# Query and key parts placed by transfers inside SBUF, two fronts between the first peaks, and matmuls of zeros in the first slots

### Which function is being tuned?

```python
x = x + tanh(g_xattn[0]) * _L0_xattn_ref(_layernorm(x), ctx_1024, ctx_1024, Wq, bq, Wk, bk, Wv, bv, Wo, bo)
x = x + tanh(g_ffn[0])   * _L0_ffn_ref(_layernorm(x), wg, W, b)
# in _L0_xattn_ref, for each batch and head:
scores = einsum('bhqd,bhkd->bhqk', Q, K) / sqrt(8)
attn   = softmax(scores)            # needs the maximum of each row of scores
out    = einsum('bhqk,bhkd->bhqd', attn, V) ; out = out @ Wo.T + bo
```

### What does the change do?

Each part goes straight from `parts` into the rows of the stack, by one transfer per product, 64 KB each, twelve to a batch. The rows of a stack are now ordered by dimension and then product, eight to a dimension, so that the 16 rows of one product are every eighth partition. Rows 6 and 7 of each eight hold zeros (queries) and the pair of ones (keys), brought by two more transfers from a tile `frame`; the peaks contract 62 rows and the scores 64, where it was 48 and 50. Three query parts of batch 0 are issued by ScalarE. The projection of batch 1 and the whole TensorE front of batch 2 move from ahead of the slots into slots -8 to -6, and batch 3's front moves to slots -2 to 3. The first six slots of peaks get one to three matmuls of zeros (512 columns, into a bank that is idle then). Some fills move to other engines or places.

```diff
+HROWS = GROUP - 2
+SROWS = GROUP
...
+ZEROS = {-8: 1, -7: 2, -6: 1, -5: 3, -4: 2, -3: 3}
...
+PLACED = {("project_qk", 1): -8, ("qk", 1): -8, ("part0", 1): -8, ("rest", 1): -8, ("part1", 1): -7, ("part2", 1): -7,
+          ("place0", 1): -7, ("place1", 1): -6, ("place2", 1): -5,
+          ("turn_xn", 2): -7, ("xnT", 2): -7, ("project_qk", 2): -6, ("qk", 2): -6,
+          ("part0", 2): -5, ("rest", 2): -5, ("part1", 2): -4, ("part2", 2): -4,
+          ("place0", 2): -4, ("place1", 2): -3, ("place2", 2): -2,
+          ("norm1", 3): -4, ("locate", 0): 17, ("kept", 0): 17}
-LATE = {3: -5, 4: -1, 5: 7, 6: 15, 7: 23}
+LATE = {3: -9, 4: -1, 5: 7, 6: 15, 7: 23}
...
+        q_places = ((0, 1, 2), (3, 4), (5,))
+        k_places = ((1, 3, 5), (2, 4), (0,))
+
+        def put(eng, batch, part, t, product):
+            eng.dma_start(stack[batch % STACKS][product::HD, t],
+                          parts[batch % 2][:, part, t, :]).then_inc(stack_in[batch % STACKS], DMA)
...
+            def frame_stack(i):
+                for product in (PARTS, PARTS + 1):
+                    sp.dma_start(stack[i][product::HD], frame[:]).then_inc(framed[i], DMA)
+
+            def put_part(batch, part):
+                wait(sp, (part0_ready, part1_ready, part2_ready)[part], batch)
                 wait(sp, st_mm, batch - STACKS, UNITS, UNITS)
+                for product in q_places[part]:
+                    put(sp, batch, part, 0, product)
+                for product in k_places[part]:
+                    put(sp, batch, part, 1, product)
...
+            sp.wait_ge(frame_set, 2)
+            frame_stack(0)
             for part in range(3):
-                store_first(part, 1)
-            for part in range(3):
-                store_first(part, 0)
-            load_first(1)
-            load_first(0)
+                put_first_keys(part)
+            for part in (1, 2):
+                put_first_queries(part)
+            frame_stack(1)
...
             first_q()
+            wait(act, part0_ready, 0)
+            for product in q_places[0]:
+                put(act, 0, 0, 0, product)
             copy_xn(1)
-            copy_qk(1)
-            copy_xn(2)
-            copy_qk(2)
...
-                        if s % 8 == 0:
-                            pe.wait_ge(stack_in[peak_batch % STACKS][s // 8], stack_landed(peak_batch))
+                        if s == 0:
+                            pe.wait_ge(stack_in[peak_batch % STACKS], stack_landed(peak_batch))
+                            if peak_batch < STACKS:
+                                pe.wait_ge(framed[peak_batch], 2 * DMA)
...
             turn_xn(1)
-            keep_busy(2)
-            project_qk(1)
-            keep_busy(2)
-            turn_xn(2)
-            keep_busy(2)
-            project_qk(2)
-            keep_busy(2)
+            keep_busy(4)
...
+                if slot in ZEROS:
+                    keep_busy(ZEROS[slot])
```

More of the change, by code:

```diff
@@ L23 @@
 PARTS = 6
-HROWS = PARTS * HD
-SROWS = HROWS + 2
 GROUP = P // 2
+HROWS = GROUP - 2
+SROWS = GROUP
 UNITS = 16
@@ L43 @@
 AT = dict(
-    statistics1=-28, norm1=-28, turn_xn=-26, xnT=-26, project_qk=-25, qk=-25,
-    part0=-24, rest=-24, part1=-23, part2=-22, store0=-23, store1=-22, store2=-21, load_stack=-19,
+    statistics1=-30, norm1=-29, turn_xn=-26, xnT=-26, project_qk=-25, qk=-25,
+    part0=-24, rest=-24, part1=-23, part2=-22, place0=-23, place1=-22, place2=-21,
     project_v=-5, place_v=-5,
@@ L78, in place @@
         return PLACED[work, batch]
-    return SLOTS * batch + AT[work] + (NEARER.get(batch, 0) if work in FRONT else 0)
+    return SLOTS * batch + AT[work]
 def due(slot, work):
@@ L104, in sem @@
             return es.enter_context(nc.semaphore(name))
-        qk_scr = [nc.dram_tensor(f"qk_scr{b}", (2, PARTS, HD, 2, PAIRS, SEQ), BF16, kind="Internal").ap()
-                  for b in range(NB)]
         mask_scr = [nc.dram_tensor(f"mask_scr{b}", (EXPERTS, SEQ), BF16, kind="Internal").ap() for b in range(NB)]
@@ L125, in build @@
         idle = sb("idle", [P, 512], BF16)
+        frame = sb("frame", [2 * HD, 2, PAIRS, SEQ], BF16)
         tg = sb("tg", [P, 2])
@@ L199, in build @@
         late_in = {b: sem(f"late_in{b}") for b in LATE}
-        idle_set, k0_mm, k0_ready, k0_split, k0_out = (
-            sem("idle_set"), sem("k0_mm"), sem("k0_ready"), sem("k0_split"), sem("k0_out"))
+        idle_set, k0_mm, k0_ready, k0_split = sem("idle_set"), sem("k0_mm"), sem("k0_ready"), sem("k0_split")
         wqk_in, wvo_in, we_in, pars_in, be_loaded = (
             sem("wqk_in"), sem("wvo_in"), sem("we_in"), sem("pars_in"), sem("be_loaded"))
-        parts_out = [sem("parts_out0"), sem("parts_out1")]
-        stack_in = [[sem(f"stack_in{i}_{half}") for half in range(2)] for i in range(STACKS)]
+        stack_in = [sem(f"stack_in{i}") for i in range(STACKS)]
+        frame_set, framed = sem("frame_set"), [sem(f"framed{i}") for i in range(STACKS)]
         max_in = [[sem(f"max_in{half}_{r}") for r in range(2)] for half in range(2)]
@@ L212, in build @@
         drawn, ident_ready, half_ready, const_ready = sem("drawn"), sem("ident_ready"), sem("half_ready"), sem("const_ready")
-        stack_ones, v_zero, v_ones, kept_zero = sem("stack_ones"), sem("v_zero"), sem("v_ones"), sem("kept_zero")
+        v_zero, v_ones, kept_zero = (
+            [sem(f"v_zero{i}") for i in range(3)], [sem(f"v_ones{i}") for i in range(3)], sem("kept_zero"))
         tg_ready, bias_mm, bias_ready, gbo_ready = sem("tg_ready"), sem("bias_mm"), sem("bias_ready"), sem("gbo_ready")
@@ L256, in wait @@
                 eng.wait_ge(s, count * unit)
-        def parts_landed(batch):
-            return (6 * (batch // 2 + 1) - (3 if batch % 2 == 0 else 0)) * DMA
         def stack_landed(batch):
-            return (2 * (batch // STACKS + 1) + (2 if batch % STACKS == 0 else 0)) * DMA
+            return 2 * PARTS * (batch // STACKS + 1) * DMA
+        q_places = ((0, 1, 2), (3, 4), (5,))
[3 more added lines that the diff above has]
+                          parts[batch % 2][:, part, t, :]).then_inc(stack_in[batch % STACKS], DMA)
         block = es.enter_context(nc.Block())
@@ L272, in _ @@
             sp.dma_start(x_sb[:, TILES:3 * TILES], x[:, TILES:3 * TILES]).then_inc(x_in[1], DMA)
[L274 to L302, removed]
@@ L304, in load_stack @@
-            def load_stack(batch):
-                sp.wait_ge(parts_out[batch % 2], parts_landed(batch))
-                wait(sp, st_mm, batch - STACKS, UNITS, UNITS)
[L307 to L314, removed]
+            def frame_stack(i):
+                for product in (PARTS, PARTS + 1):
+                    sp.dma_start(stack[i][product::HD], frame[:]).then_inc(framed[i], DMA)
@@ new lines, in put_part, with put_first_keys @@
+            def put_part(batch, part):
+                wait(sp, (part0_ready, part1_ready, part2_ready)[part], batch)
+                wait(sp, st_mm, batch - STACKS, UNITS, UNITS)
+                for product in q_places[part]:
+                    put(sp, batch, part, 0, product)
+                for product in k_places[part]:
+                    put(sp, batch, part, 1, product)
+            def put_first_keys(part):
+                sp.wait_ge(k0_split, (1, 3, 4)[part])
+                for product in k_places[part]:
+                    put(sp, 0, part, 1, product)
@@ L316, in load_quarter, with put_first_queries @@
+            def put_first_queries(part):
+                sp.wait_ge((part0_ready, part1_ready, part2_ready)[part], 1)
+                for product in q_places[part]:
+                    put(sp, 0, part, 0, product)
             def load_quarter(batch, q):
@@ L363, in _ @@
                 for part in range(3):
-                    b = due(slot, f"store{part}")
+                    b = due(slot, f"place{part}")
                     if b is not None and b > 0:
[L366 to L369, removed]
+                        put_part(b, part)
+                if slot in (-3, -1):
+                    frame_stack(2 if slot == -3 else 3)
                 b = due(slot, "store_mask")
@@ L403, in draw_first, with fill_frame, frame_last_values, zero_kept @@
                 nc.gpsimd.memset(minus_half[:], -0.5).then_inc(half_ready, 1)
-            def fill_ones(i):
-                nc.gpsimd.memset(stack[i][:, 1].bitcast(F32), TWO_ONES).then_inc(stack_ones, 1)
+            def fill_frame():
+                nc.gpsimd.memset(frame[:, 0], 0.0).then_inc(frame_set, 1)
+                nc.gpsimd.memset(frame[:, 1].bitcast(F32), TWO_ONES).then_inc(frame_set, 1)
+            def frame_last_values():
+                nc.gpsimd.memset(vaug[2][:], 0.0).then_inc(v_ones[2], 1)
+                pool.wait_ge(v_ones[2], 1)
+                ones_of = vaug[2][:].rearrange("z t (p r) c -> z (t p) (r c)", r=2)
+                for r in range(2):
+                    column = r * 32 + 2 * HD + r
+                    nc.gpsimd.memset(ones_of[:, :, column:column + 1], 1.0).then_inc(v_zero[2], 1)
```

(46 more changed lines are left out.)

### Where does the old version spend its time?

The page is one execution under the profiler, slowest core; times in us unless marked ns, Lnnn a source line. Parts: engine busy times, 40 slices in busy tenths (PEclk is TensorE's granted clock), DMA queues, the critical chain, the costliest instruction groups (busy, mean ns, idle before and its releaser), DMA issues. The chain is left out here.

```text
span 188.3 us, 4743 instructions
## 1 busy us (share of the span) xinstructions
PE 163.1 (87%) x1583; PEld 95.3 (51%) x1584; DVE 139.5 (74%) x372; ACT 103.7 (55%) x242; POOL 108.1 (57%) x212
## 2 busy tenths in 40 slices
PE   7977688878986978799989999999999999969960
PEld 2533113434543534366657666676665666736550
DVE  2889996696998489839886986997898762159593
ACT  2332045686965566756676666676776666521230
POOL 3499804075746484658669857429426642964740
PEclk9999555999998799969999999999999999999997
DMA  5566696205395617751554364213003001300002
GB/s 163 173 189 215 135 252 174 74 7 163 82 221 167 179 49 218 211 136 54 173 148 80 100 201 106 81 33 113 5 31 112 5 1 39 105 28 3 0 14 71
DMA packets 22295, 20.31 MB, mean 108 GB/s; under 512 B 2032, under 2 KB 17920, under 8 KB 22272
## 3 DMA queue, kind: packets, MB, share of 16 engines
q1 hardware_dynamic: 21368, 19.20, 37.1%
q10 hardware_dynamic: 904, 0.81, 1.4%
HBM read 12.51 MB, written 7.36 MB: 106 GB/s over the span
## 5 line engine op out<-in xcount | busy, mean ns | idle before, releaser
L860 DVE TENSOR_REDUCE negmax<-peak_ps 128x2 f32<-128x512 f32 x128 | 81.9, 683 | 20.2 <-PE peak_ps L1183 19.4
L679 ACT ACTIVATE probs<-st_ps 128x512 f32<-128x512 f32 x128 | 70.9, 593 | 31.7 <-PE st_ps L1193 31.5
L1183 PE MATMUL peak_ps<-stack 48*128 48x256 bf16 x256 | 45.6, 289 | 8.1 <-DVE negmax L860 7.0
L1193 PE MATMUL st_ps<-stack 50*128 50x256 bf16 x256 | 43.7, 283 | 0.0
L1234 PE MATMUL o_ps<-probs,vaug 128*32 128x256 f32 x512 | 36.4, 404 | 0.0
L1183 PEld LDWEIGHTS peak_ps<-stack 48*128 48x128 bf16 x256 | 18.0, 96 | 32.3 <-DVE negmax L860 18.2
L531 POOL TENSOR_TENSOR masked<-x2T,mask 128x512 f32<-128x512 f32 x24 | 27.5, 1161 | 0.2 <-DMA mask<-mask_scr 0.2
L1326 PE MATMUL y_ps<-weT,masked 128*128 128x128 f32 x176 | 24.0, 280 | 0.0
L1326 PEld LDWEIGHTS y_ps<-weT,masked 128*128 128x128 f32 x176 | 21.4, 192 | 1.7 <-issue 0.9
L1234 PEld LDWEIGHTS o_ps<-probs,vaug 128*32 128x32 f32 x512 | 13.7, 112 | 11.2 <-issue 4.5
L1193 PEld LDWEIGHTS st_ps<-stack 50*128 50x128 bf16 x256 | 18.1, 96 | 1.9 <-ACT probs L679 0.8
(11 more groups left out here) (168 smaller groups left out, 258.5 us busy)
## 6 DMA issues: line engine op xcount, KB each, us to landing
stack<-qk_scr SPq DMA_DIRECT2D x28, 192.0 KB, 4.0
qk_scr<-parts SPq DMA_DIRECT2D x16, 192.0 KB, 2.4
mask<-mask_scr SPq DMA_DIRECT2D x6, 512.0 KB, 3.8
qk_scr<-parts SPq DMA_DIRECT2D x16, 128.0 KB, 2.2
qk_scr<-parts SPq DMA_DIRECT2D x16, 64.0 KB, 1.6
x_sb<-in_x SPq DMA_DIRECT2D x6, 128.0 KB, 3.0
stack<-qk_scr SPq DMA_DIRECT2D x8, 96.0 KB, 2.4
out<-res SPq DMA_DIRECT2D x6, 128.0 KB, 2.0
```

The source lines that it names most:

```text
L679: nc.scalar.activation(probs[:, s], st_ps[s % 2][:], ACT.Exp, scale=SCALE).then_inc(exp_ready, 1)
L860: nc.vector.tensor_reduce(negmax[:, half, :, r, p], peak_ps[s % 2][:].rearrange("z (t k) -> z t k", t=TILES), axis=AX.X, op=ALU.max, negat ...
L1183: made = nc.tensor.matmul(peak_ps[s % 2][:, t * SEQ:(t + 1) * SEQ], stack[batch % STACKS][rows, 0, pair, t * P:(t + 1) * P], stack[batch % ...
L1193: made = nc.tensor.matmul(st_ps[s % 2][:, t * SEQ:(t + 1) * SEQ], stack[batch % STACKS][rows, 1, pair, t * P:(t + 1) * P], stack[batch % S ...
```

### How fast was the old version?

| | before |
|---|---|
| time, median of 3 runs | 191.44 us (190.47 to 191.54) |
| the profiled execution's own time | 190.01 us |
| its span | 188.3 us |
| mean granted TensorE clock | 0.94 |
| TensorE matmul busy (PE) | 163.1 us, 87% |
| VectorE busy (DVE) | 139.5 us, 74% |
| ScalarE busy (ACT) | 103.7 us, 55% |
| GpSimd busy (POOL) | 108.1 us, 57% |
| first peak, last peak start | 15.6 us, 149.8 us |
| chain that ended last, TensorE's share | 41% |

### What was expected?

It took VectorE to pace the peaks-alone slots after the first-peak wait, and TensorE to be the chain from the middle on. 191.4 - 2.3 - 1.2 + 0.5 gave about 188.4 us; predicted 188.3 us, range 185.0 to 191.3.

### Faster or slower?

| | before | after |
|---|---|---|
| time, median | 190.95 us (190.06 to 191.54) | 205.86 us (201.22 to 209.62) |
| the profiled execution's own time | 190.01 us | 201.22 us |
| its span | 188.3 us | 199.5 us |
| mean granted TensorE clock | 0.94 | 0.951 |
| TensorE matmul busy | 163.1 us | 163.7 us |

The kernel became slower: the ratio is 1.06, with a 95% interval of 1.047 to 1.073.

What follows compares the result with a forecast made beforehand.

Steps and rivals of the forecast that it cites:

- The earlier first peak: Start of the kernel: one hop instead of two brings the first peak from 15.61 to near 13.3 us, about 2.3 saved.
- The price of an issue: Batch 0's parts on SyncE's queue: at most 0.67 us each, six in 4.04, last issue ending between 11 and 12.5 us.
- What is won early should reach the end: From the middle on TensorE is the chain, so early savings should last to the end; no size of its own.
- The clock in the first slots: Peaks-alone slots: if twelve zero matmuls hold the clock, 1 to 1.5 us comes back in slot 0; 1.2 in the sum.
- Projections between peaks, 0.5 us: Projections of batches 1 and 2 between peaks, some 1.3 us of TensorE each, exceed the two banks' cover: 0.5 us lost.
- The way to the other side that was named: Zeros don't hold the clock; TensorE limits the six slots, some 5 us longer, about 194 us; slower was given 0.11.

### Why was the prediction wrong?

The forecast was 188.3 us, faster; measured were 205.86 us against 190.95. The main cause is SyncE's queue. Each batch now has twelve placing transfers (parts straight into the stack) that hold the queue some 0.64 us each, about 7.7 us in a row, and the small loads of row maxima that the scores wait for stand behind them in the same queue. Before, six stores (3.1 us) stood ahead of such a load and four loads behind it. In the profiled execution TensorE stood 5.1, 2.5 and 2.9 us at three such loads, and its lag behind the kernel before grew there from 0.3 to 11.6 us. With only these loads given to ScalarE's queue, and all 93 placing transfers left on SyncE, the time fell from 205.86 to 196.20 us, from 6.0% above the kernel before to 3.2%, and the lag hardly grew any more behind the first load of half maxima (6.5 us there, 6.7 at the end; what was lost ahead of it comes below). With the moved fronts put back and the zeros taken out in both kernels, giving these loads to ScalarE took the time from 205.70 us to 190.48 us, level with the kernel before (ratio 1.004, 0.9995 to 1.009).

- **The earlier first peak** (one hop for two, 2.3 us saved): the mechanism was right, the size somewhat large. The first peak moved from 15.6 to 13.9 us. It needs the moved fronts too: with the new transfers alone it started at 15.78 us, because TensorE's projections stood ahead of it.
- **The price of an issue** (at most 0.67 us, six in 4.04): it held, 0.64 us with the gap. But it was used for batch 0 alone. This is one half of the step that failed: no sum was made of the same price over the other batches' queue, 24 transfers of batches 1 and 2 between 17 and 35 us, and twelve a batch after that. From 17 to 38 us the queue did nothing but issue, and the loads of batch 4's input rows, for which VectorE stood 1.2 us, came at the end of that line.
- **"What is won early should reach the end", as TensorE is the chain from the middle on**: the other half, and the step at which the forecast turned. It holds while TensorE's inputs are in time; the transfers that bring them had moved into a longer line. The lead of 1.7 us at the first peak was a lag of 3.4 us at the first values, at 33 us; up to 75 us it was made good but for 0.3 us, and then the three waits for maxima came.
- **The clock in the first slots**: the granted clock between 20 and 30 us was 0.98 of full speed (2.4 GHz) where it had been 0.50 (1.2 GHz). Yet the first group of values took 1.93 us as before, for the clock fell to 0.50 at about 30 us, when TensorE had stood for 3.1 and 1.0 us. The 1.2 us weren't got. With the placing transfers put three slots later in both, the kernel with zeros took 197.35 us and the one without 198.67, which their intervals don't tell apart.
- **Projections between peaks, 0.5 us**: for batches 1 and 2, which the term counted, the size was about right: the lead over the kernel before went from 1.7 us at the first peak to 0.9 us at slot -2, the first with scores proper. Batch 3's front, moved as well, was put at nothing. Its transpose on TensorE, now in slot -2, stood 3.1 us for normalised rows that GpSimd made only after the split of batch 2, and the peaks behind it in the program stood with it. Fronts and zeros together cost 5.7 us with the small loads on ScalarE (196.20 against 190.48).
- **The way to the other side that was named** (the zeros don't hold the clock, TensorE becomes the limit of the first six slots, 194 us) isn't what happened: the clock held there (0.98 from 20 to 30 us), slot -2 began at 24.4 us, 0.9 us earlier than before, and the loss lies behind it.

The Trainium skill ("DMA: Bandwidth & Descriptors", section "Issuing engines are not separate DMA queues") says that issuing from several engines saves only the sequencer's time to start a transfer, usually small beside the transfer. The first half agrees in that the placing transfers landed in 2.1 us whichever engine issued the small loads; what these were spared is the issue time of the transfers ahead of them. The second doesn't hold here: an issue was 0.60 us beside 2.1 us to landing, and moving the 28 small loads took the kernel from 6.0% to 3.2% above the one before.

Open: what the 5.7 us of the fronts are made of. It isn't the wait for batch 3's rows alone: the changed kernel had the same wait and was 0.3 us behind at 75 us, while the kernel with the small loads on ScalarE was 6.5 us behind at the same step. Between them lie a granted clock of 0.66 against 1.00 from 40 to 50 us, and waits of 0.9 to 1.4 us for exponentials of ScalarE, which had the loads to issue.

### What carries over to other kernels?

Moving fewer bytes (15.06 MB, where it was 20.31) and taking out a hop buys nothing if the transfers become more and stand in one queue that issues in order: add up the issue time of every transfer on that queue for one period of the loop, and see what small, urgent transfer is queued behind them. A transfer that the next matmul waits for belongs on another queue than the bulk; putting the bulk behind one such load made the next one wait here (197.35 us). The other queue isn't free either: each small load held ScalarE's about 0.62 us ahead of exponentials that TensorE needs. And work moved into a gap of an in-order engine must have its inputs ready there, or the gap only moves.

### What did the runs show of the hardware that was not expected?

- A transfer from SBUF to SBUF held the issuing queue 0.60 to 0.62 us, whether it moved 64 KB or 4 KB; one between SBUF and device memory about 0.44 us (medians of the rows above). Straight behind placing transfers, though, one with device memory took 0.49 to 0.59 us (mask_scr at 77.04 us, weT at 60.94, out at 118.29, in the changed kernel).
- The same instructions didn't get the same clock. Up to about 24 us TensorE's program is the same in four of these kernels, zeros and all, and in the profiled executions the granted clock from 18 to 24 us was 1.00 in the changed one and with the loads on ScalarE, 0.99 with the placing transfers three slots later, and 0.50 with batch 3's front two slots later as well. In the last, TensorE had stood 1.0 us for its first normalised rows, up to 7.08 us, where the changed kernel hadn't waited; whether that made the difference isn't shown.

```profile
18.00:24.00 6.00, 5.54 (x28) 1.00 0.39 98
```

```profile
18.00:24.00 6.00, 6.00 (x20) 0.50 0.26 67
```

(Length; TensorE's busy time and instructions; clock; DMA share; GB/s; first the changed kernel, then the one with batch 3's front later.)
